# Eight RoPE units' phase work one step later, and three values' transfers issued by two queues

### What is the reference?

```
xn = layernorm(x)                                       # x: 4 x 2048 x 2048
q, k, v = xn Wq + bq, xn Wk + bk, xn Wv + bv            # 16 q heads, 8 k and v heads, of 128
q, k = rope(q), rope(k)
p(y)  = (y / max(|y|, 1e-6)) R                          # R: 64 x 128
f(y)  = [sin p(y), cos p(y)] / sqrt(128)
kv[b, s] = sum over heads h of f(k)[b, h, s] v[b, h, s] # per position s: 128 x 128
s = (f(q) kv) Wo + bo
g = silu(fwht(silu(xn W1) * (xn W3)) W2)                # 8192 hidden, Hadamard transform over them
out = x + s * g
```

### Which lines change?

Three things. First, the phase work of units 40, 41 and 42 moves one step later (to steps 54, 55 and 56), unit 43 stays in step 56 and comes second in it, behind unit 42; units 44 to 47 stay. The sines move along: `sine(40)` to ACT's step 55, `sine(41)` to 56, `sine(42)` and `sine(43)` both in 57. Second, values 8, 9 and 10 are issued half by SP (parts 0 and 1) and half by ACT (parts 2 and 3). Third, ACT's half stands where ACT's earlier values stand, at the end of steps 58, 59 and 60, behind that step's sine and `mix_out`.

```diff
+LATE = {40: 54, 41: 55, 42: 56, 43: 56, 44: 57, 45: 58, 46: 59, 47: 60}
+
+
+def phases_at(gs):
+
+    return [y for y in range(48) if LATE.get(y, y + LAG) == gs]
...
-    def turn_value(q, v):
+    def turn_value(q, v, parts=range(4)):
...
-        for j in range(4):
+        for j in parts:
             q.dma_start(bass.AP(VS, (hf * 4 + j) * 16 * 64 * 128 + tt * 8 * 128, [[64 * 128, 16], [1, 1024]]),
...
         for v in range(8, NV):
-            turn_value(sp, v)
+            turn_value(sp, v, range(2) if v < 11 else range(4))
...
-            if 0 <= gs - LAG - 1 < NUNIT:
-                sine(gs - LAG - 1)
+            for y in phases_at(gs - 1):
+                sine(y)
...
             for p in pairs_at(gs, MIX_STEP):
                 mix_out(p)
-            if 0 <= gs - 50 < 8:
-                turn_value(a, gs - 50)
+            if 0 <= gs - 50 < 11:
+                turn_value(a, gs - 50, range(4) if gs < 58 else range(2, 4))
...
-            y, u = gs - LAG, gs - 1
-            if 0 <= y < NUNIT:
+            u, ys = gs - 1, phases_at(gs)
+            for y in ys[:1]:
                 phase(y)
             if 0 <= u < NUNIT:
                 rope_cos(u)
-            if 0 <= y < NUNIT:
+            for y in ys[:1]:
                 turn(y)
             if 0 <= u < NUNIT:
                 rope_sin(u)
-            if 0 <= y < NUNIT:
+            for y in ys[:1]:
+                remain(y)
+            for y in ys[1:]:
+                phase(y)
+                turn(y)
                 remain(y)
```

### What did one profiled run look like?

One profiled execution on the slowest core, in us unless ns is written; L12 is line 12 of the kernel. 1 busy time (PEld: TensorE's weight loads), 2 busy tenths in 40 slices (PEclk: granted clock), 3 DMA queues, 4 the chain that ended last, 5 costly groups with the idle time before them and its releaser, 6 DMA issues.

```text
span 1638.6 us, 24251 instructions; the slowest of 8 cores (1623.2 to 1638.6 us)
## 1 busy us (share of the span) xinstructions
PE 1582.1 (97%) x7422; PEld 733.0 (45%) x7568; DVE 992.2 (61%) x1644; ACT 476.3 (29%) x779; POOL 204.5 (12%) x374
## 2 busy tenths in 40 slices
PE   4999999899999999999999999999999999999998
PEld 2444444544444444444444444444444444444443
DVE  4567796642446766777658778786666970251322
ACT  2667673400033333333333333333331100100111
POOL 3111110010011111011011001000111212211110
PEclk9999999999999999999999999999999999999999
DMA  9888868399999999999999998987959999979994
GB/s 219 180 149 159 190 144 165 73 165 176 193 150 171 173 171 165 173 160 174 171 162 168 182 188 145 170 159 155 161 122 272 210 167 161 148 200 265 269 293 137
DMA packets 117292, 289.02 MB, mean 176 GB/s; under 512 B 19968, under 2 KB 34304, under 8 KB 111024
## 3 DMA queue, kind: packets, MB, share of 16 engines
q0 software_dynamic: 54816, 192.44, 67.7%
q1 hardware_dynamic: 57744, 93.98, 21.2%
q10 hardware_dynamic: 4608, 1.05, 0.3%
HBM read 386.15 MB, written 51.74 MB: 267 GB/s over the span
## 4 chain that ended last, share of the span: by engine, by line
PE 77%; DMA 13%; DVE 4%; issue 2%; SPq 2%; ACT 1%; DVEq 0%; POOL 0%; ACTq 0%; POOLq 0%
PE p L953 47%; PE p L975 19%; DMA SD<-STG 6%; PE p L764 5%; DMA BC<-RD 2%; PE p L916 2%; PE p L780 2%; DMA OUT<-XR 1%; DMA RD<-NM 1%; DMA XR<-XFFN 1%; SPq L572 1%; DVE BN L1210 1%; DMA W<-WKQ 1%; DMA XT<-XATT 1%; DVE NM L1266 1%
## 5 line engine op out<-in xcount | busy, mean ns | idle before, releaser
L953 PE MATMUL p<-XNTF,W 128*128 128x512 bf16 x2007 | 464.8, 379 | 2.2
L975 PE MATMUL p<-W,DT 128*128 128x512 bf16 x1757 | 386.5, 379 | 3.3 <-DVE XB L1472 1.3
L953 PEld LDWEIGHTS p<-XNTF,W 128*128 128x128 bf16 x2048 | 200.4, 98 | 241.6
L975 PEld LDWEIGHTS p<-W,DT 128*128 128x128 bf16 x1792 | 175.2, 98 | 214.1 <-issue 3.7
L953 PE MATMUL p<-XS,W 128*128 128x512 bf16 x1003 | 234.8, 379 | 1.1
L764 PE MATMUL p<-XNTA,W 128*128 128x512 bf16 x768 | 173.6, 379 | 3.7 <-DMA W<-WKQ 2.1
L654 POOL DMA_DIRECT2D W<-W x128 | 67.6, 529 | 698.9 <-PE p L953 606.0
L953 PEld LDWEIGHTS p<-XS,W 128*128 128x128 bf16 x1024 | 100.3, 98 | 121.1 <-issue 0.5
L1403 DVE TENSOR_TENSOR SNX<-SNX,p 128x512 f32<-128x512 f32 x64 | 44.0, 687 | 133.1 <-PE p L953 131.8
L1429 DVE TENSOR_TENSOR DT<-DT 128x1024 bf16<-128x1024 bf16 x160 | 110.2, 689 | 15.9 <-ACT DT L1125 6.5
L764 PEld LDWEIGHTS p<-XNTA,W 128*128 128x128 bf16 x768 | 74.2, 98 | 91.3 <-issue 5.2
(11 more groups left out here) (121 smaller groups left out, 1587.4 us busy)
## 6 DMA issues: line engine op xcount, KB each, us to landing
W<-W POOLq DMA_DIRECT2D x128, 512.0 KB, 8.6
W<-TD POOLq DMA_DIRECT2D x64, 512.0 KB, 9.5
PB<-W2U POOLq DMA_DIRECT2D x28, 1024.0 KB, 15.5
TD<-PB SPq DMA_DIRECT2D x28, 1024.0 KB, 17.6
W<-W2U POOLq DMA_DIRECT2D x48, 512.0 KB, 8.9
W<-WKQ POOLq DMA_DIRECT2D x24, 512.0 KB, 10.6
BC<-RD SPq DMA_DIRECT2D x48, 256.0 KB, 7.0
W<-WO POOLq DMA_DIRECT2D x16, 512.0 KB, 12.2
```

The costliest lines, as they stand in the source:

```text
L953: ins = t.matmul(P[b][:, :], w, x_part(p, k), start=(k == 0 and p in (A11B11, S1T1)), stop=(k == 7), skip_group_check=True)
L975: return t.matmul(P[DB[b]][:, :], stationary(r, kp, b // 2), w, start=(kp == 0 and r in (P5, P1, P2)), stop=(kp == 31), skip_group_check=True)
```

### What were the times without the change?

| | us |
|---|---|
| median of 3 runs | 1643.82 (1643.1 to 1861.96) |
| profiled execution | 1640.14 |
| its span, slowest core (core 4) | 1638.6 |
| spans of the 8 cores | 1623.2 to 1638.6 |
| PE busy on core 4 | 1582.1 (97%) |
| steps 48 to 63 on core 4, first to last value matmul | 245.2 to 320.6 |

### Did it help?

The edit cost 0.67% of the run time.

The changed kernel takes 1652.5 us (median) against 1643.1 for the kernel before in the same comparison, 9.4 us more; the ratio is 1.0067, 95% interval 1.0048 to 1.0086. That is slower by 0.5 to 0.9%, within the 2% that count as no change; 1653 had been forecast against 1643.8. The profiled execution has core 4 as its slowest again.

A forecast was written before the change was run, and what follows sets the result against it. PE, busy 97% of the span, was taken to bound the kernel, so only its gaps and clock count. The terms -1.0 + 5.1 + 2.8 + 2.1 = +9.0 us on the median 1643.8 gave 1653, range 1643 to 1661.

The forecast's parts named there:

- `mix(0)`: Value 8 on two queues: issue time saved at unchanged landing latency moves `mix(0)` by -1.0 us.
- gap before `mix(4)`: Value 9's half on ACT, behind `mix_out(3)` and a weight load, lands late: +5.1 us.
- the clock after it: PE's clock falls after the gap before `mix(4)`, as after `mix(0)`: +2.8 us.
- gap before `mix(8)`: Value 10's half on ACT goes out behind `mix_out(7)`, with no weight load beside it: +2.1 us.
- the phases' zero: Later phase steps shorten value 7's gap, but PE then waits for value 8: nothing gained at the end.
- The passage of the shift to the end: After the values, everything hangs on PE's steps, so the shift passes through to the program's end.
- the bound +0.7: Bound for `mix(0)`: all of `remain(44)`'s delay and nothing gained, as the wait is then for the DMA engines.
- rival A: ACT's parts not held behind the weight load; both new gaps short, clock stays: +3.0 us, 1647; 17%.
- Rival B: Clock falls at both new gaps before `mix(4)` and `mix(8)`, value 8 gains nothing: +15 us, 1659; 10%.
- Rival C: Not slower: value 8 lands near 289.4, no clock drop at `mix(0)`, both new gaps short: -2.9 us, 1641; 8%.

The follow-up runs named there:

- phases alone: Kernel before with only the phases' new steps, values 8 to 10 whole on SP: ratio 1.0003, stretch 106.3 us.
- queues alone: Kernel before with only values 8 to 10 split over SP and ACT, phases in their old steps: ratio 1.0052, stretch 116.5 us.
- transfers ahead of the copies: Changed kernel with ACT's value transfers of a step placed before its `mix_out` copies: ratio 0.9999, stretch 107.5 us.
- the traded gaps: Changed kernel with POOL's third weight load of Wo in step 61 instead of 60: ratio 1.0067, stretch 117.3 us.
- value 8 on ACT, phases late: Kernel before with the phases' new steps and value 8 whole on ACT ahead of step 58's sine: ratio 1.0001, stretch 107.3 us.
- late loads, phases late: Kernel before with the phases' new steps and Wo's four weight loads in steps 60 to 63: ratio 0.9953, stretch 100.4 us.
- late loads on the kernel before: Kernel before with only Wo's four weight loads moved to steps 60 to 63: ratio 0.9954, stretch 102.0 us.
- Without a load beside either half: Changed kernel with Wo's third and fourth weight loads in steps 62 and 63 instead of 60 and 62: ratio 1.0033, stretch 111.4 us.

### Why was the prediction right, and where not?

The forecast's four terms, against the same differences in core 4's traces:

| term | forecast | measured | how |
|---|---|---|---|
| `mix(0)` | -1.0 | -1.8 (mean of cores -0.6) | 288.52 - 242.24, against 293.27 - 245.17, from value 0's first matmul on |
| gap before `mix(4)` | +5.1 | +5.65 | 301.33 - 294.38 = 6.95, against 1.30 |
| the clock after it | +2.8 | +2.4 | 307.61 - 301.33 = 6.28, against 3.90 |
| gap before `mix(8)` | +2.1 | +2.1 | 311.04 - 307.61 = 3.43, against 1.30 |

They add to +8.4 on core 4. It gained 0.9 that was not in the sum: the low clock after `mix(0)` lasted shorter this time (294.38 - 288.52 = 5.86 against 6.74 us). That makes +7.5 at `mix(8)`; over all cores the stretch gives +9.4.

**Shown by experiment:** the order on ACT (phases alone, queues alone, transfers ahead of the copies), the weight load's share (the traded gaps) and the phases' zero. The passage of the shift to the end is read from the traces.

**Right in size, wrong inside: value 8.** The step took "the issue saved at an unchanged latency" and put `remain(44)` 0 to 0.7 us later. In the trace the last `BC<-RD` transfer, which follows it, went out at 281.90, 39.66 us after value 0's first matmul, against 283.13 and 37.96 before: 1.7 us later. DVE's timeline shows why: phase 44 found no data.

```profile
279.68 0.69 DVE L1236 TENSOR_TENSOR BC<-QK,BC 128x512 f32<-128x512 bf16 x1 [1.91 <-DMA BC<-RD]
```

That transfer went out at 272.51, 0.4 us behind a weight load (272.11, POOL's row above), and took 7.0 us to land. And the latency of value 8 did not stay. Its last part on SP went out 40.81 us after value 0's first matmul, against 40.75 before: no issue time was saved. It took 5.22 us to land instead of 7.11, and that is where core 4's gain comes from. The two errors cancelled in part, so that the -1.0 came near was luck.

Over the cores the two queues moved `mix(0)` not at all: it came at 47.2 us both with them and without where the phases are late, and at 47.8 before against 47.9 with the two queues alone. The next table has the one of value 8's four parts that landed last, as a mean over the 8 cores, in us after value 0's first matmul:

| kernel | issued | took | landed |
|---|---|---|---|
| before | 41.0 | 6.6 | 47.6 |
| two queues alone | 39.8 | 7.8 | 47.6 |
| phases alone | 42.9 | 4.0 | 47.0 |
| changed | 41.2 | 5.7 | 46.9 |
| value 8 on ACT, phases late | 41.7 | 6.4 | 48.1 |
| late loads, phases late | 40.9 | 2.1 | 43.0 |
| late loads on the kernel before | 41.9 | 2.3 | 44.1 |

With the weight loads in flight, a part that goes out earlier takes longer and lands no earlier; with them away the same part, issued no earlier, took 2.1 us. What bounds that wait is what the bound +0.7 had named, the DMA engines. The Trainium skill ("DMA: Bandwidth & Descriptors", Issuing engines are not separate DMA queues) has issuing from several engines save the issue time only; the two queues alone agree, with the last part out some 1.2 us earlier and landed at 47.6 both times.

**Wrong in its reason: rival A.** It rightly lost, but not as argued. It held that turns between queues would let the small part through. The changed kernel's DMA queues from 297.5 to 299.5 us (packets, MB, share of 16 engines) show that turns are taken:

```profile
q0 software_dynamic: 98, 0.40, 99.0%
q10 hardware_dynamic: 96, 0.02, 9.3%
```

POOL's queue and ACT's moved 98 and 96 packets in the same time, one for one. But one of ACT's is 256 bytes and one of POOL's 4 KB. ACT's half is 288 packets and the load 128 of its size, so the half cannot finish before the load does. The Trainium skill (the same page, Queues, rings and completion order) has each DMA engine take turns between queues by packets, typically of some 9 to 17 descriptors. This trace shows turns too, but after every single transfer of 4 KB or of 256 bytes, and the measurement decides. The turn does not help whoever brings the small pieces. The +5.1, sized by parts that got no turn, thus came near by another route. The 105 packets of the earlier trace rows are another case: SP's parts, issued 1.4 us behind the load, got no turn until it was nearly through. In the changed kernel SP's parts of value 11 did the same. Nor is SP's queue always held: on core 0 of the kernel before, a part that it issued 1.4 us behind the load of 307.41 landed at 312.75, the load at 314.75. Why ACT's parts got turns and SP's got none here was not tried.

**Rival B** (the clock falls at both gaps) did not come on any core of the changed kernel: the clock fell at the gap before `mix(4)` on all eight, at that before `mix(8)` on none. **Rival C** (not slower) needed value 8 before 289.4; counted from value 0's first matmul that is 44.2 us, and `mix(0)` came at 45.6 to 50.8. Its condition was sound: the late loads did bring `mix(0)` to 43.2.

### What carries over to other kernels?

Before a transfer moves to another engine's queue, write down what stands ahead of it in that engine's list, and whether any of it needs a result that comes just before the consumer: then the transfer's whole latency is exposed, 2 us here when quiet. Splitting a transfer over two queues can save issue time at most, and here the landing took longer by as much. What helped was to move the bulk loads that nobody needs yet out of the way: 0.5%, under the 2% that count, for a change of their four steps. And do not count on a small transfer of many short packets to end ahead of a bulk load that is issued beside it: value 9's half landed at 301.1 us on core 4, the load at 300.6. That is no rule in either direction. Of the 105 parts of values that the changed kernel's eight cores issued within 1.5 us behind a weight load from 230 to 325 us, 33 landed before the load.

### What did the runs show of the hardware?

A gap of 2 us in PE can be followed by the low clock, or not, at the same size. Without a load beside either half, core 4 waited 1.93 us before `mix(4)`, at 297.75, and kept 1.00; core 7 waited 1.98, at 294.37, and got 0.50 behind it. The stretches of the two cores, core 4 first:

```profile
298.00:300.50 2.50, 2.50 (x18) 1.47 (x16) 1.77 (x3) 1.17 (x2) 0.00 (x0) 1.00 0.18 39
```

```profile
296.00:298.60 2.60, 2.60 (x10) 1.18 (x9) 0.69 (x1) 0.59 (x1) 0.00 (x0) 0.50 0.06 13
```

Three of the 16 such gaps in that run had a fall behind them. Both cores had waited some 5 us before `mix(0)` (4.89 and 5.04) and had been at the low clock after it; why the one fell again and the other did not is open. The three cores that fell again had come through the first low stretch faster: from `mix(0)` to `mix(4)` they took 8.9 us, the other five 9.7 to 10.1. But with the weight load one step later cores 4 and 6 took 9.0 and 9.1 and kept the full clock after gaps of 1.94 and 2.07. Nor is a longer gap a sure sign: with the phases alone core 5 waited 3.73 us before `mix(0)` and ran on at 1.00.
